# Cross attention on Trainium2: the projections of the next chunk among the maximum passes of this one

## The chip, the cores and the metric

The program runs on one core of a Trainium2 chip. The metric is device time in microseconds (us) of one execution. Engines: TensorE (PE, matmuls; PEld is its weight load), VectorE (DVE), ScalarE (ACT), GpSimd (POOL) and SyncE (SP, which issues DMAs). Each has its own queue and works it off in order; semaphores tie them together.

## What is computed

Three layers stand one behind the other, each added to x: cross attention, self attention, a switched feed-forward. The change touches only the first one:

```
x   = layernorm(x)                        # 16 batches x 64 tokens x 256
q   = x @ Wq.T ; k = ctx @ Wk.T ; v = ctx @ Wv.T   # ctx: 16 x 1601 x 256, 16 heads of 16
s   = q k' + rel_bias[bucket(key - query)]         # differs only for the first 256 keys
s   = where(mask, s, -1e9)
out = softmax(s) v @ Wo.T ; x = x + out
```

## The kernel before

`prologue` makes the normed x, q and the tables. `cross_attention` then runs one long software pipeline over 16 batches x 13 key tiles (`NKT` = 13; a tile is 128 keys, the last one 65). A step of it, tile slot g (from `FIRST` on; negative ones are the lead-in), belongs to tile t = g mod 13 of batch g // 13. In it PE issues the scores of the tile (`pe_scores`, L436 and L437, keys on the partitions, into one of two halves of psS), then the first half of the slot's uses, then the values of the tile before (`pe_values`, L448, into psO), then the other half of the uses. ScalarE makes exp of each tile (L497); for t = 0 and 1 VectorE first adds the near bias (L540). At t = 1 VectorE copies the sums of the batch before out of psO (`dve_copy_out`, L546, sem o_copied), and the values of tile 0 wait for that.

The uses prepare batch j while the scores of batch j - 1 run. The keys of a batch come in four chunks (`CHUNKS`: 2, 4, 4 and 3 tiles; 256, 512, 512 and 322 columns). A use is written (j, c, kind, i):

- K i (i = 0, 1): the keys of chunk c, six matmuls (L393; high and low parts). ScalarE copies the bank in two pieces (L473, kHL), VectorE subtracts in two pieces for the low part (L509, sem k_lo).
- V i: the values of two tiles (the last one of one), six matmuls a tile (L400); ScalarE copies them (L479, sem v_out).
- A p (p = 0 to 7): the maximum pass of head pair p over the chunk, one matmul (L406) and one reduction of VectorE (L516, sem maxed). It reads the keys that K has written: A 0 to 3 those of K 0, A 4 to 7 those of K 1.
- S 0 and 1: the shift rows. VectorE reduces all maxima of the batch to cm (L521), PE turns it (L411), ScalarE puts it into q2 (L486, sem shift_out), which the scores of batch j need.
- D (denominators, L415, VectorE's reciprocal L524) and, for odd batches, Y (output projection, L419): put into slots t = 2 and t = 4.

All uses share a ring of three banks of psW, in the order of the list `order`: use n waits until use n - 3 has been read, whatever kind either is:

```
def bank(n):
    return psW[:, n % 3, :]
...
        if n >= 3:
            pe.wait_ge(*bank_read(n - 3))
```

`uses_of(j)` lists the uses of a batch, each with a share of time, and the shares spread them over 13 slots that start two tiles (`LEAD`) before batch j - 1. ScalarE, VectorE and PE go through `slots[g]` in the same order. Behind the slot with K 0 of a chunk (`splits`), ScalarE splits the next chunk of ctx into cH, POOL makes cL (L552, sem ctx_lo), and SP loads the chunk after that. POOL also builds mneg and near (at g + 8 a multiple of 13), qh (g + 5) and q2 (g - 1) of a batch at fixed slots.

Of the kernel before, what the change touches and what calls it, by code (L numbers as in the profile page):

```python
# [18 lines left out]
B, TQ, DM = 16, 64, 256  # L19
# [7 lines left out]
NKT = len(KTILES)  # L27
CHUNKS = [(0, 1), (2, 3, 4, 5), (6, 7, 8, 9), (10, 11, 12)]
NC = len(CHUNKS)
CSPAN = [(KTILES[c[0]][0], sum(KTILES[t][1] for t in c)) for c in CHUNKS]  # L30
# [242 lines left out]
def cross_attention(nc, d, s, sb, sem):  # L273
# [4 lines left out]
    ctx, V, x1 = s["ctx"], s["V"], s["x1"]  # L278
    HG = 4
    PAIRS = H // 2  # L280
    PTR, QR, K2R, LEAD = 3, 3, 3, 2
# [29 lines left out]
    s_full, near_added, exp_out, pv_done = sem("s_full"), sem("near_added"), sem("exp_out"), sem("pv_done")  # L311
    o_copied, o_norm = sem("o_copied"), sem("o_norm")

    def uses_of(j):

        for c in range(NC):
            yield (j, c, "K", 0), 1.3
            yield (j, c, "V", 0), 1.0
            yield from (((j, c, "A", p), 0.8) for p in range(2))
            yield (j, c, "K", 1), 1.3  # L320
            yield from (((j, c, "A", p), 0.8) for p in range(2, 4))
            if len(CHUNKS[c]) > 2:
                yield (j, c, "V", 1), 1.0
            yield from (((j, c, "A", p), 0.8) for p in range(4, PAIRS))
        yield from (((j, 0, "S", i), 0.6) for i in range(2))

    FIRST, LAST = -NKT - LEAD, NKT * B + 5
    slots = {g: [] for g in range(FIRST, LAST + 1)}
    for j in range(B):
        listed = list(uses_of(j))  # L330
        whole, done = sum(share for _, share in listed), 0.0
        for use, share in listed:
            slots[NKT * (j - 1) - LEAD + int(NKT * done / whole)].append(use)
            done += share
    for b in range(B):
        slots[NKT * (b + 1) + 2].insert(0, (b, 0, "D", 0))
        if b % 2:
# [17 lines left out]
    def at_least(eng, sm, value):  # L355
        if value > 0:
            eng.wait_ge(sm, value)

    def groups(c):
        return [CHUNKS[c][0:2], CHUNKS[c][2:]]  # L360

    def width(c):
        return CSPAN[c][1] + CSPAN[c][1] % 2
# [1297 lines left out]
```

## Time and profile before

| | us |
|---|---|
| median of 3 runs | 1577.3 (1574.9 to 1577.52) |
| profiled execution | 1571.0 |
| its span in the trace | 1569.2 |
| first maximum pass | 67.3 |
| first scores of batch 0 | 115.4 |
| last exp of the cross attention starts | 956.2 |

PE is busy for 87% of the span, VectorE for 61%, ScalarE for 49% and POOL for 41%. From the first scores on the loop repeats itself batch by batch. The rest of the program, behind some 958 us, is not touched by the change.

How such rows are read: a row of the timeline has the start and the duration in us, the engine, the line, the operation and out<-in; in brackets the idle time of the engine before it and what ended it. PE's matmuls overlap, so their pitch (start to start) tells the rate and not the duration.

### The profile page before, as it was taken

How to read it: one execution, taken by the hardware profiler on the slowest of the kernel's cores; microseconds unless marked ns; L12 is line 12 of the kernel's file. 1: busy time of each engine (PE TensorE's matmuls, PEld its weight loads, DVE VectorE, ACT ScalarE, POOL GpSimd, SP SyncE). 2: the span in 40 equal slices, each digit the busy share in tenths (PEclk: the TensorE clock that was granted, in tenths of full speed). 3: DMA queues.
4: the chain of work that ended last, by engine and by line, in shares of the span. 5: the costliest groups of instructions: out<-in, count | busy, mean ns of one | idle time of the engine just before them, and what ended most of it. 6: DMA issues, size and time to landing. Idle time of an engine off the chain costs nothing. (4 is left out here: it accounts for less than half of the span.)

```text
span 1569.2 us, 34961 instructions
## 1 busy us (share of the span) xinstructions
PE 1367.1 (87%) x14106; PEld 1110.2 (71%) x14106; DVE 964.1 (61%) x2456; ACT 764.4 (49%) x1285; POOL 647.7 (41%) x514
## 2 busy tenths in 40 slices
PE   4579899989989998998999896755889999999997
PEld 2467778778777877877787774433777777777775
DVE  5465655665665566566656552275596766766767
ACT  0135555555555555555555553244563444444443
POOL 1343243323424232342333200274325777777764
PEclk9689999999999999999999997887999999999999
DMA  2312332222223222222322213200001111011000
GB/s 68 113 48 66 72 86 55 70 71 67 58 67 85 60 66 72 67 57 70 84 57 67 58 37 128 94 1 1 0 2 54 54 55 54 1 54 54 1 1 28
DMA packets 69761, 86.47 MB, mean 55 GB/s; under 512 B 18801, under 2 KB 57313, under 8 KB 68193
## 3 DMA queue, kind: packets, MB, share of 16 engines
q1 hardware_dynamic: 69600, 84.25, 19.1%
q8 instruction: 112, 1.84, 0.5%
q14 instruction: 49, 0.39, 0.1%
HBM read 54.85 MB, written 3.15 MB: 37 GB/s over the span
## 5 line engine op out<-in xcount | busy, mean ns | idle before, releaser
L552 POOL TENSOR_TENSOR cL<-ctx,cH 128x512 fp32r<-128x512 f32 (+1 forms) x64 | 121.5, 1899 | 590.4 <-ACT cH L460 590.4
L497 ACT ACTIVATE pT<-psS,mcols 128x1024 f32<-128x1024 f32 (+1 forms) x208 | 250.8, 1206 | 208.5 <-PE psS L437 139.7
L516 DVE CUSTOM_DVE_ANT_0 psW<-psW,mneg 128x512 f32<-128x512 f32 (+1 forms) x384 | 234.5, 646 | 107.3 <-PE psW L406 105.4
L509 DVE TENSOR_TENSOR kHL<-psW,kHL 64x512 fp32r<-64x512 f32 (+2 forms) x256 | 146.6, 573 | 192.3 <-ACT kHL L473 187.9
L436 PE MATMUL psS<-qh,kHL 128*128 128x256 f32 (+1 forms) x832 | 210.1, 286 | 0.0
L437 PE MATMUL psS<-q,k 128*128 128x256 f32 (+1 forms) x832 | 206.9, 281 | 0.0
L406 PE MATMUL psW<-kHL,qh 128*128 128x512 f32 (+2 forms) x512 | 171.8, 384 | 23.1 <-DVE kHL L509 14.2
L1388 ACT ACTIVATE f_part<-f_psU,f_gate 128x256 f32<-128x256 f32 x256 | 107.3, 471 | 162.1 <-PE f_psU L1506 162.1
L1347 POOL TENSOR_TENSOR f_acc<-f_acc,f_part 128x512 f32<-128x512 f32 x128 | 165.3, 1291 | 31.2 <-ACT f_part L1388 31.0
L473 ACT ACTIVATE kHL<-psW 64x512 fp32r<-64x512 f32 (+2 forms) x256 | 127.2, 497 | 78.5 <-PE psW L393 74.3
L1405 DVE SCALAR_TENSOR_TENSOR f_vh<-f_psV,f_gate,f_vh 128x128 f32<-128x128 f32 x448 | 155.0, 346 | 7.4 <-PE f_psV L1478 0.5
L436 PEld LDWEIGHTS psS<-qh,kHL 128*128 128x128 f32 (+1 forms) x832 | 154.4, 186 | 4.8
L437 PEld LDWEIGHTS psS<-q,k 128*128 128x128 f32 (+1 forms) x832 | 154.0, 185 | 4.0
L448 PE MATMUL psO<-pT,V 128*17 128x64 f32 x6656 | 133.4, 220 | 18.8 <-DVE oT L546 18.0
L400 PE MATMUL psW<-wH,cH 128*128 128x256 f32 (+1 forms) x416 | 124.6, 300 | 26.4 <-DVE kHL L509 26.4
L448 PEld LDWEIGHTS psO<-pT,V 128*17 128x17 f32 x6656 | 97.7, 97 | 66.4 <-issue 47.2
L406 PEld LDWEIGHTS psW<-kHL,qh 128*128 128x128 f32 x512 | 86.9, 191 | 45.6 <-DVE kHL L509 17.0
L400 PE MATMUL psW<-wL,cH 128*128 128x256 f32 (+1 forms) x416 | 118.1, 284 | 0.0
L400 PE MATMUL psW<-wH,cL 128*128 128x256 f32 (+1 forms) x416 | 117.8, 283 | 0.0
L393 PE MATMUL psW<-cH,wH 128*128 128x512 f32 (+2 forms) x256 | 98.2, 384 | 18.1 <-DVE mx L516 9.2
L1478 PE MATMUL f_psV<-f_vH,f_xH 128*128 128x512 f32 x256 | 107.2, 419 | 3.1 <-PEq L1069 3.1
L479 ACT ACTIVATE V<-psW 128x512 f32<-128x512 f32 (+1 forms) x112 | 63.4, 566 | 91.4 <-PE psW L400 89.5
(207 smaller groups left out, 2958.1 us busy)
## 6 DMA issues: line engine op xcount, KB each, us to landing
k<-kHL SPq DMA_DIRECT2D x192, 128.0 KB, 2.4
ctx<-in_ctxT SPq DMA_DIRECT2D x32, 512.0 KB, 4.4
vraw<-in_vw SPq DMA_DIRECT2D x8, 1024.0 KB, 5.1
oraw<-in_ow SPq DMA_DIRECT2D x8, 1024.0 KB, 7.2
ctx<-in_ctxT SPq DMA_DIRECT2D x16, 321.0 KB, 3.3
ctx<-in_ctxT SPq DMA_DIRECT2D x16, 256.0 KB, 3.5
m<-in_mask SPq DMA_DIRECT2D x16, 200.1 KB, 3.7
q_store<-qD SPq DMA_DIRECT2D x1, 2048.0 KB, 6.4
```

The lines of the kernel that those rows point to most:

```text
L400: mm = pe.matmul(bank(n)[0:kw, z * DM:z * DM + DM], a[:, r, k, a0:a0 + kw], b[:, 1, k, :], start=(q == 0), stop=(q == len(prods) - 1))
L406: mm = pe.matmul(bank(n)[:, 0:w], qh[:, j % QR, i // 2, (i % 2) * P:(i % 2) * P + P], kHL[par][:, i // 2, k0:k0 + w], start=True, stop=True)
L436: pe.matmul(o, kHL[b % 2][:, h, a:a + kw], qh[:, b % QR, h, :], start=True, stop=False, skip_group_check=True)
L437: mm = pe.matmul(o, k2[:, at, h, col:col + kw], q2[:, b % 2, h, :], start=False, stop=True, skip_group_check=True)
L448: mm = pe.matmul(psO[r:r + DK + 1, x * TQ:x * TQ + TQ], V[b % 2][0:kw, t, h, :], pT[0:kw, g % PTR, h * TQ:h * TQ + TQ], start=(t == 0 and ...
L473: act.activation(kHL[par][rows, 2 * i + g, k0:k0 + w], bank(n)[rows, 0:w], ACT.Copy).then_inc(k_hi, 1)
L497: act.activation(pT[0:kw, g % PTR, :], psS[0:kw, g % 2, :], ACT.Exp, bias=s["mcols"][0:kw, 1, t, b:b + 1], scale=s["mcols"][0:kw, 0, t, b: ...
L509: v.tensor_tensor(kHL[par][other, 2 * i + g, k0:k0 + w], bank(n)[rows, 0:w], kHL[par][rows, 2 * i + g, k0:k0 + w].bitcast(F32), ALU.subtra ...
L516: v.tensor_tensor_reduce(bank(n)[:, 0:w], bank(n)[:, 0:w], bias, 1.0, -3e38, ALU.add, ALU.max, mx[:, par, i, c:c + 1]).then_inc(maxed, 1)
L552: pool.tensor_tensor(cL[:, x % 2, :, 0:w], ctx[:, x % 2, :, 0:w], cH[:, x % 2, :, 0:w].bitcast(F32), ALU.subtract)\
L1347: pool.tensor_tensor(acc[:, t, :, :], acc[:, t, :, :], part[:, x, :, :], ALU.add).then_inc(acc_step, 1)
L1405: v.scalar_tensor_tensor(out=vh[:, r, :], in0=src, scalar=gate_of(h, t, 0, e), in1=vh[:, r, :], op0=ALU.mult, op1=ALU.add).then_inc(v_step, 1)
```

## The change

The list of uses no longer starts anew with each batch. `use_stream` makes one stream over all 64 chunks: the K and V uses of chunk n + 1 stand one at a time before pairs of maximum passes of chunk n (K 0, A A, V 0, A A, K 1, A A, V 1, A A). The S uses of a batch stand behind the first pair of maxima of the next batch. The shares are new (they depend on the width), they are spread over the slots as one stream, counted so that the first maximum stands at slot -15 as before, and `FIRST` is six slots earlier, with room for the projections ahead of it. `groups` is only moved. D and Y keep their slots, and all waits are those of before.

```diff
-    def uses_of(j):
-
-        for c in range(NC):
-            yield (j, c, "K", 0), 1.3
-            yield (j, c, "V", 0), 1.0
-            yield from (((j, c, "A", p), 0.8) for p in range(2))
-            yield (j, c, "K", 1), 1.3
-            yield from (((j, c, "A", p), 0.8) for p in range(2, 4))
-            if len(CHUNKS[c]) > 2:
-                yield (j, c, "V", 1), 1.0
-            yield from (((j, c, "A", p), 0.8) for p in range(4, PAIRS))
-        yield from (((j, 0, "S", i), 0.6) for i in range(2))
-
-    FIRST, LAST = -NKT - LEAD, NKT * B + 5
+    def use_stream():
+
+
+        def projections(x):
+            j, c = divmod(x, NC)
+            for i in range(2):
+                yield (j, c, "K", i), 0.35 + 1.4 * CSPAN[c][1] / 512
+                if i < len(groups(c)) and groups(c)[i]:
+                    yield (j, c, "V", i), 0.35 + 0.7 * len(groups(c)[i])
+        yield from projections(0)
+        rows = []
+        for x in range(B * NC):
+            j, c = divmod(x, NC)
+            maxima = [((j, c, "A", p), 0.35 + 0.23 * CSPAN[c][1] / 512) for p in range(PAIRS)]
+            others = list(projections(x + 1)) if x + 1 < B * NC else []
+            for n in range(4):
+                yield from others[n:n + 1]
+                yield from maxima[2 * n:2 * n + 2]
+                if n == 0:
+                    yield from rows
+                    rows = []
+            if c == NC - 1:
+                rows = [((j, 0, "S", i), 0.7) for i in range(2)]
+        yield from rows
+
+    FIRST, LAST = -NKT - LEAD - 6, NKT * B + 5
```

Lines behind the change are numbered 12 higher in the changed kernel. What stands in PE's queue, with the semaphores that a row waits for:

First place, tile t = 1 of batch 6. Before, V (L400, of which the last two matmuls are shown) and a maximum (L406) stand ahead of the values (L448) of tile 0:

```order
L400 MATMUL psW<-wL,cH 128x256
L400 MATMUL psW<-wH,cL 128x256
L406 MATMUL psW<-kHL,qh 128x512 [waits qh_ready,k_lo,maxed]
L448 MATMUL psO<-pT,V 17x64 [waits o_copied,exp_out]
L448 MATMUL psO<-pT,V 17x64 x15
L406 MATMUL psW<-kHL,qh 128x512 [waits k_lo]
L436 MATMUL psS<-qh,kHL 128x256 [waits exp_out,k2_in1]
```

In the changed kernel the same values (now L460) have the scores and two maxima (L418) ahead of them, and V (L412) behind:

```order
L449 MATMUL psS<-q,k 128x256
L418 MATMUL psW<-kHL,qh 128x512 [waits qh_ready,k_lo,maxed]
L418 MATMUL psW<-kHL,qh 128x512 [waits maxed]
L460 MATMUL psO<-pT,V 17x64 [waits o_copied,exp_out]
L460 MATMUL psO<-pT,V 17x64 x15
L412 MATMUL psW<-wH,cH 128x256 [waits k_lo]
```

V has moved from ahead of the wait on o_copied to behind it.

Second place, the end of tile t = 12 of batch 5. Before, K of chunk 0 (256 columns) is followed by maxima of the same chunk, the last of which waits for the keys (k_lo):

```order
L393 MATMUL psW<-cH,wL 128x256
L406 MATMUL psW<-kHL,qh 128x256 [waits maxed]
L448 MATMUL psO<-pT,V 17x64 [waits exp_out]
L448 MATMUL psO<-pT,V 17x64 x15
L406 MATMUL psW<-kHL,qh 128x256 [waits maxed]
L406 MATMUL psW<-kHL,qh 128x256 [waits qh_ready,k_lo]
```

In the changed kernel K belongs to chunk 1 (L405, 512 columns), the maxima between to chunk 0, and V is the third use behind K:

```order
L405 MATMUL psW<-cH,wL 128x512
L418 MATMUL psW<-kHL,qh 128x256 [waits qh_ready,k_lo,maxed]
L460 MATMUL psO<-pT,V 17x64 [waits exp_out]
L460 MATMUL psO<-pT,V 17x64 x15
L418 MATMUL psW<-kHL,qh 128x256 [waits maxed]
L412 MATMUL psW<-wH,cH 128x256 [waits k_lo]
```

The wait on k_lo has moved from a maximum to the V use, where it stands for K's bank.

Third place, tile t = 10 of the changed kernel, where the first S use (L423) now stands; before, both S uses followed maxima at the end of t = 10:

```order
L405 MATMUL psW<-cH,wL 128x512
L418 MATMUL psW<-kHL,qh 128x256 [waits qh_ready,k_lo,maxed]
L460 MATMUL psO<-pT,V 17x64 [waits exp_out]
L460 MATMUL psO<-pT,V 17x64 x15
L418 MATMUL psW<-kHL,qh 128x256 [waits maxed]
L423 MATMUL psW<-identr,cm 128x128 [waits cm_ready,k_lo]
L423 MATMUL psW<-identr,cm 128x128 x3
```

S waits for cm and for the bank of the K use three before it.

The uses of one period of the changed kernel, in PE's order ("|" marks the values of the tile before), are: t = 9: K A A | A A; 10: K A | A S; 11: S V | A A; 12: K A | A V; 0: A A | K; 1: A A | V; 2: D A | A K; 3: A A | V; 4: A A | K A (with Y first in every second batch); 5: A V | A A; 6: K A | A V; 7: A A | K A; 8: A V | A A. Before: 9: A V | A A; 10: A A | S S; 11: K V | A A; 12: K A | A A; 0: A A | A K; 1: V A | A; 2: D K A | A V; 3: A A | A A; 4: K V | A (with Y first in every second batch); 5: A K | A A; 6: V A | A A; 7: A K | V; 8: A A | K A.

## Rows read from the trace of the kernel before

**Rows 1.** The page: busy time, share of the span, instructions.

```profile
PE 1367.1 (87%) x14106; PEld 1110.2 (71%) x14106; DVE 964.1 (61%) x2456; ACT 764.4 (49%) x1285; POOL 647.7 (41%) x514
```

**Rows 2.** Busy time by stretch; last columns: TensorE's granted clock, DMA share, GB/s.

```profile
389.15:443.03 53.88, 48.98 (x689) 42.09 (x689) 32.99 (x87) 31.40 (x42) 18.51 (x12) 1.00 0.27 69
443.03:498.65 55.62, 50.83 (x697) 43.52 (x697) 33.85 (x89) 31.41 (x42) 18.91 (x12) 1.00 0.26 67
67.30:115.40 48.10, 37.24 (x177) 29.64 (x177) 29.57 (x88) 17.82 (x32) 19.91 (x13) 0.85 0.21 52
881.20:928.80 47.60, 43.67 (x589) 37.08 (x588) 31.03 (x80) 24.85 (x32) 6.28 (x3) 1.00 0.15 38
```

**Rows 3.** Waits in 389.15 to 443.03: us in total, times, longest.

```profile
PEld psW L400 <- DVE kHL L509: 2.0, 2, 1.4
PE psW L406 <- DVE kHL L509: 1.7, 2, 0.9
...
PE psO L448 <- DVE oT L546: 1.2, 1, 1.2
...
PE psW L411 <- DVE cm L521: 0.7, 1, 0.7
```

**Rows 4.** Timeline, tiles 0 to 2 of batch 5.

```profile
393.31 0.40 PE L393 MATMUL psW<-cH,wL 128*128 128x512 f32 x1
393.55 0.28 PE L436 MATMUL psS<-qh,kHL 128*128 128x256 f32 x1
...
393.75 1.21 ACT L473 ACTIVATE kHL<-psW 64x512 fp32r<-64x512 f32 x2 [0.84 <-PE psW L393]
...
394.37 1.41 DVE L509 TENSOR_TENSOR kHL<-psW,kHL 64x512 fp32r<-64x512 f32 x2 [1.61 <-ACT kHL L473]
...
395.81 1.23 DVE L540 TENSOR_TENSOR psS<-psS,dT 128x1024 f32<-128x1024 f32 x1
395.81 0.28 PE L400 MATMUL psW<-wH,cL 128*128 128x256 f32 x1
395.93 0.42 PE L406 MATMUL psW<-kHL,qh 128*128 128x512 f32 x1
...
396.95 0.41 DVE L546 COPY oT<-psO 128x256 f32<-128x256 f32 x1
...
397.51 0.64 PE L448 MATMUL psO<-pT,V 128*17 128x64 f32 x32 [1.16 <-DVE oT L546]
...
398.08 0.50 PE L406 MATMUL psW<-kHL,qh 128*128 128x512 f32 x1
...
399.37 0.59 PE L415 MATMUL psW<-oT,den_rows 128*128 128x256 f32 x2
...
400.00 1.76 DVE L524 RECIPROCAL oR<-psW 128x256 f32<-128x256 f32 x1 [0.62 <-PE psW L415]
```

**Rows 5.** Timeline of the lead-in: POOL, PE and VectorE.

```profile
67.14 2.36 POOL L552 TENSOR_TENSOR cL<-ctx,cH 128x1024 fp32r<-128x1024 f32 x1
...
73.02 0.63 PE L393 MATMUL psW<-cL,wH 128*128 128x512 f32 x1
73.45 0.63 PE L393 MATMUL psW<-cH,wL 128*128 128x512 f32 x1
...
77.88 0.70 DVE L516 CUSTOM_DVE_ANT_0 psW<-psW,mneg 128x512 f32<-128x512 f32 x1 [0.61 <-PE psW L406]
...
89.74 0.70 DVE L516 CUSTOM_DVE_ANT_0 psW<-psW,mneg 128x512 f32<-128x512 f32 x1 [0.61 <-PE psW L406]
```

**Rows 6.** VectorE by form, 391.7 to 501.2: busy, mean ns of one, idle before.

```profile
L516 DVE CUSTOM_DVE_ANT_0 psW<-psW,mneg 128x321 f32<-128x321 f32 x16 | 7.6, 515 | 5.9 <-PE psW L406 5.8
...
L509 DVE TENSOR_TENSOR kHL<-psW,kHL 64x322 fp32r<-64x322 f32 x8 | 3.9, 491 | 3.9 <-ACT kHL L473 3.8
```

**Rows 7.** Timeline of POOL: the next batch's qb and qh.

```profile
427.57 2.33 POOL L569 TENSOR_TENSOR qb<-qs,head_rows 128x256 f32<-128x256 f32 x4
429.97 1.04 POOL L575 CAST qh<-qb 128x1024 fp32r<-128x1024 f32 x1
```

More of the change, by code:

```diff
@@ L312, in cross_attention, with groups @@
     o_copied, o_norm = sem("o_copied"), sem("o_norm")
-    def uses_of(j):
-        for c in range(NC):
-            yield (j, c, "K", 0), 1.3
-            yield (j, c, "V", 0), 1.0
-            yield from (((j, c, "A", p), 0.8) for p in range(2))
-            yield (j, c, "K", 1), 1.3
-            yield from (((j, c, "A", p), 0.8) for p in range(2, 4))
-            if len(CHUNKS[c]) > 2:
-                yield (j, c, "V", 1), 1.0
-            yield from (((j, c, "A", p), 0.8) for p in range(4, PAIRS))
-        yield from (((j, 0, "S", i), 0.6) for i in range(2))
-    FIRST, LAST = -NKT - LEAD, NKT * B + 5
-    slots = {g: [] for g in range(FIRST, LAST + 1)}
[L329 to L334, printed above, removed]
+    def groups(c):
+        return [CHUNKS[c][0:2], CHUNKS[c][2:]]
+    def use_stream():
[21 more added lines that the diff above has]
+    FIRST, LAST = -NKT - LEAD - 6, NKT * B + 5
+    slots = {g: [] for g in range(FIRST, LAST + 1)}
+    listed = list(use_stream())
+    whole = sum(share for _, share in listed) / B
+    done = -sum(share for _, share in listed[:listed.index(next(x for x in listed if x[0][2] == "A"))])
+    for use, share in listed:
+        slots[math.floor(NKT * done / whole) - NKT - LEAD].append(use)
+        done += share
     for b in range(B):
@@ L357, in at_least @@
             eng.wait_ge(sm, value)
-    def groups(c):
-        return [CHUNKS[c][0:2], CHUNKS[c][2:]]
     def width(c):
```

## The prediction, as it was put on record

> **What bounds the kernel now.** I read the page first: TensorE (PE) is busy for 87% of the span, VectorE 61%, ScalarE 49% [rows 1]. So PE's queue sets the time, and the question is where it stands still. Next the busy time by stretch [rows 2]. The attention loop of batches 1 to 13 is periodic: a batch takes 53.9 us (389.15 to 443.03), and 55.6 us where a Y use falls into it (every second one), both at the full clock, 2.4 GHz.
>
> How much of the 53.9 is work of PE? The issue pitches stand in the timeline [rows 4]: a K matmul of 512 columns is followed 0.24 us later by the next, a 256-column one 0.12 later, the values of a tile take 0.57 (397.51 to 398.08). Per batch that is 24 K matmuls (6 a use, two uses a chunk; 0.12, 0.23, 0.23 and 0.15 by the chunk's width) 8.7 us, 78 V matmuls 9.2, 32 maxima 5.8, 104 score matmuls 12.3, 13 tiles of values 7.4, the S and D uses 1.2: 44.6, and 0.17 a tile for the joints between uses, 2.2 in all. Sum 46.8, so PE stands still for 7.1 us of 53.9. The list of waits names most of it [rows 3]: V uses held by the keys' subtract 1.5 to 2.0, maxima held by it 1.7, the values of tile 0 held by the copy-out of the batch before 1.2 and S held by cm 0.7. This is latency of the ring of three banks of psW, not load of an engine.
>
> **What a K use holds.** Its bank is free when VectorE's second subtract is done. By [rows 4]: last matmul 393.31, ScalarE's first copy 393.75, subtracts 394.37 to 395.78. That is 2.47 us after the last matmul began and 2.24 after its issue (0.23). The third use behind a K use needs this bank, so the uses and scores between must fill 2.24 us, or PE waits. With 322 columns (a subtract takes 491 ns in place of some 700, [rows 6]) it is 1.75.
>
> **The change, part by part.** Work is neither added nor taken away; order and places change. I use the tile t (0 to 12) of a batch as the clock; at each tile PE issues scores (1.05 us with the joint), the first half of the listed uses, the values of the tile before, then the other half.
>
> Taken away: a maximum that stands just behind the K use whose keys it reads. In the kernel before this is the wait of the fourth maximum of chunk 0 at t = 12 (0.9, [rows 3]); also the K use right behind D at t = 2 no longer queues its subtract behind VectorE's reciprocal, and S no longer waits for cm (0.7), which now has three uses of room. Together that gives back 3 to 4 us of the 7.1.
>
> Put in its place: short maxima now stand between K and the third use behind it. Tile by tile, with the order shown ahead:
> - t = 12: K (512), maximum, values, maximum, V. Cover 0.12 + 0.57 + 0.12 = 0.8 against 2.24: V waits 1.4.
> - t = 10: K (512), maximum, values, maximum, S. The same cover: S waits 1.4.
> - t = 9: scores, K (256), two maxima, values, two maxima. K's copies wait for the tile's exp. The same pattern stands at t = 12 before and cost 1.0; here one more maximum stands behind it, whose bank comes free when VectorE has done the maximum after K, 0.5 later (515 ns, [rows 6]): 1.5.
> - t = 6: K (322), maximum, values, maximum, V. Cover 1.03 against 1.75 and 0.2 for the exp in ScalarE's way: 0.9.
> - t = 1: before, the values of tile 0 had scores, V (1.42) and a maximum ahead of them, and started 3.96 after the scores (393.55 to 397.51): subtract of the K use at the end of t = 0, then near add (395.81), copy-out (396.95), each in VectorE's order. The chain stays, since t = 0 ends in K again (2.24, 0.1 for an exp in ScalarE's way, 1.14, 0.56: 4.05). But V now stands behind the values, so only 1.5 us of scores and maxima cover it: wait 2.5 in place of 1.2. Behind that wait stand V, all of t = 2 and its D.
> - t = 2: D, maximum, values, maximum, K. D's bank is free when the reciprocal ends, 2.4 us after D began (399.37 to 401.76); cover 1.25: K waits 1.15.
> - the other seven tiles: K at the end of a tile, with the next tile's scores and two maxima as cover (2.1 against 2.24), about 0.4 in all.
> Sum 1.4 + 1.4 + 1.5 + 0.9 + 2.5 + 1.15 + 0.4 = 9.25, against 7.1. A batch takes 46.8 + 9.25 = 56.05: **2.15 us longer**. Batch 0 has no copy-out and no D, so it gains and loses about nothing; 13 batches give 28 us.
>
> I made the same walk over t = 0, 1 and 2 of the kernel before, as a test of it: 4.3, 4.8 and 6.75 us where the trace has 4.40, 4.87 and 6.82. It is short by about 0.1 a tile, so its error is at most some 1 us a batch, on the side of slower.
>
> **The lead-in** (before the first scores) is 48.1 us before, from the first maximum (67.3) to the first scores [rows 2]. Now PE has K of chunk 1 ahead of the first maximum, and waits for cL (67.14 + 2.36 = 69.5, [rows 5]); six matmuls at the lower clock, 0.43 each (73.02 to 73.45), bring the first maximum to 72.1. From there all of batch 0's chunks pass (a chunk of 512 columns took 11.9 us before, first maximum to first maximum, 77.88 to 89.74; with K, two maxima, wait 1.8, V, two maxima, wait 0.5, twice, it is 12.1), 41.5 us with the narrow ones, and then S and half a chunk more than before: K (512) twice, V twice, six maxima and their waits, 11.5. Scores begin near 125.1 in place of 115.4: **9.7 us later**. Of this 5.7 is PE work that is now missing at the other end: the last tiles with uses, t = 0 to 11 of batch 14, took 47.6 [rows 2] and by the same walk take 42.5: **5.1 us less**.
>
> Sum: 28 + 9.7 - 5.1 = 32.6. On the profiled execution's own 1571.0 that is 1603.6; the median of the runs shown is 1577.3, 0.4% above it, so the forecast is 1610.
>
> **Other queues that are moved past.** ScalarE's split of a chunk follows the K use of the chunk before, now some three tiles earlier relative to its use; POOL's lo part takes 2.36 and has three tiles (over 9 us). POOL builds qh of the next batch behind the split of its chunk 1: ScalarE's two steps of some 0.9 each, then 2.36, 2.33 and 1.04 [rows 7], so ready 7.5 us after the first K use of the batch, while the first maximum comes 10.5 after it. That is cover of 3 us; gone, it would cost the missing part each batch. SP's key copies and loads are bounded by the same counts as before and run four tiles ahead. I cost these at nothing.
>
> **A rule beside the row.** In steady state the clock is 1.00, in the lead-in, where PE waits more often, 0.85 [rows 2]. The Trainium skill, TensorE: Matmul & The Clock Gate, section A second HAM failure mode: psum-queue depth-cycling, says that cycling through PSUM banks with many small idle times between groups of matmuls can make the clock swing between its two levels. By that rule this change could cost more than its waits. The trace agrees so far only in the lead-in.
>
> **The rivals.**
> 1. *Clock.* The waits at t = 9 to 2 (8 us of 32) bring PE to the lower level again and again. For: the lead-in's 0.85. Against: the kernel before stands still for 7.1 us a batch and keeps 1.00. Price: with 0.85 the 46.8 us of work take 55, of which the waits swallow about half: 4 us a batch, 55 in all, 1665.
> 2. *The cover is enough: faster.* The waits behind K at t = 6, 10 and 12 would be those of a covered K (0.2) in place of 1.4, 1.4 and 0.9. For: the maxima's own wait for keys does vanish. Against: it takes a bank free 0.9 us after K's issue, and the rows say 2.24. Then 9.25 - 3.1 = 6.15, 0.95 less than now: 13 x 0.95 = 12 less, 4.6 more at the ends, 1570. It decides at about 6.75 us of waits a batch: below that the change gains.
> 3. *Half of it.* VectorE and ScalarE overlap better than the walk has it, or maxima clear faster: waits 7.6 to 8: 1577 + 6 to 12 + 4.6, 1588 to 1594.
> 4. *The lead-in absorbs its extra work* (it is bound by POOL's chain and not by banks): 9.7 falls to 3: 1603, inside the range.
>
> **How the numbers follow.** Forecast as walked 0.75; rival 1 0.05; rival 2 0.08; rival 3 0.09, of which 0.04 under 1592; no measurable change 0.03. The range 1591 to 1624 holds the forecast with 1 us a batch to either side (13) and the lead-in's bounds (3 to 12), and leaves out 0.05 above and about 0.14 below. About 0.2% is what a measurement of this kernel can tell from no change. Faster by more than that 0.09, within 0.04, slower 0.87.
>
> **What would show it.** Right: the batch period of the scores 56 us (57.8 with Y) in place of 53.9 (55.6); the values of tile 0 held by oT for 2.5 in place of 1.2; V and S uses held by the subtract (kHL) three times a batch with 0.9 to 1.4; no wait on cm; first scores near 125. Wrong: a period at or under 53.5, K-to-V waits under 0.5, a clock under 1.00 between the first scores and the last, or a wait on qh or cL on PE.

## The result, and the profile after

| | before | after |
|---|---|---|
| median of the runs beside one another | 1576.1 | 1641.4 |
| ratio, with its 95% interval | | 1.0418 (1.0391 to 1.0445) |
| profiled execution | 1571.0 | 1644.0 |
| its span | 1569.2 | 1642.2 |
| first scores of batch 0 | 115.4 | 133.6 |
| from the first scores of batch 0 to those of batch 14 | 765.8 | 817.1 |

The change makes the kernel 65 us slower. Forecast were 1610, 33 us slower, with a range up to 1624: the direction is right, the size is half of what came, and the range missed it. The busy line of the page and TensorE's clock in its 40 slices, to be read beside [rows 1]:

```profile
PE 1395.8 (85%) x14106; PEld 1124.9 (68%) x14106; DVE 959.2 (58%) x2456; ACT 769.3 (47%) x1285; POOL 648.4 (39%) x514
...
PEclk9699999999999999999999999689798999999999
```

The same number of instructions, 85% in place of 87%: PE stands still more. But its busy time also grew, by 28.7 us, with not one instruction more: matmuls ran slower. The busy time by stretch shows both. The columns are the stretch, its length, then the busy time of PE, PEld, DVE, ACT and POOL, TensorE's granted clock, DMA share and GB/s. First the lead-in, batches 0 to 13, the tiles t = 0 to 10 of batch 14, then batches 5, 6 and 7, and a stretch inside tile t = 1 of batch 6:

```profile
67.30:133.56 66.26, 43.62 (x209) 34.72 (x209) 34.19 (x99) 21.11 (x37) 26.31 (x19) 0.85 0.22 56
133.56:950.69 817.13, 714.93 (x9648) 605.45 (x9647) 459.94 (x1213) 445.14 (x589) 262.09 (x168) 0.98 0.25 63
950.69:996.99 46.30, 40.89 (x553) 34.35 (x551) 26.17 (x68) 20.94 (x27) 3.87 (x2) 0.93 0.11 26
422.49:479.44 56.95, 49.52 (x691) 41.72 (x689) 32.71 (x86) 31.72 (x42) 18.54 (x12) 1.00 0.25 65
479.44:539.60 60.16, 52.66 (x698) 44.70 (x697) 33.45 (x88) 31.73 (x42) 18.89 (x12) 0.97 0.23 62
539.60:598.06 58.46, 51.03 (x691) 43.18 (x689) 32.70 (x86) 31.74 (x42) 18.54 (x12) 0.97 0.25 64
486.90:490.30 3.40, 3.40 (x44) 3.21 (x39) 1.05 (x4) 0.71 (x1) 2.04 (x1) 0.50 0.55 155
```

Batch 5 takes 56.95 in place of 53.88 [rows 2], at a clock of 1.00. Batch 7 has the same work and takes 58.46 at 0.97, batch 6 (with Y) 60.16 at 0.97. The last row is the cause of these two: for 3.4 us the granted clock is 0.50, which is 1.2 GHz. Nine of the batches 1 to 13 have one such stretch (a drop of the clock, in what follows), each beginning in tile t = 1, and three more come behind them, at 957.9 (tile t = 1 of batch 14), 992.1 and 1005.7. Before, the loop had 1.00 throughout from batch 1 on.

The waits of batch 5 (422.5 to 479.4; us in total, times, longest), those of TensorE's queues:

```profile
PEld psW L412 <- DVE kHL L521: 3.4, 5, 1.3
...
PE psO L460 <- DVE oT L558: 2.4, 1, 2.4
PE psW L412 <- DVE kHL L521: 1.9, 3, 1.1
...
PEld psW L423 <- DVE kHL L521: 1.3, 1, 1.3
PEld psW L418 <- DVE kHL L521: 1.1, 1, 1.1
PE psW L423 <- DVE kHL L521: 1.1, 1, 1.1
PE psW L418 <- DVE kHL L521: 1.0, 1, 1.0
PEld psW L405 <- DVE oR L536: 0.9, 1, 0.9
```

Against [rows 3]: the wait on oT has doubled (1.2 to 2.4), S (L423) no longer waits for cm but 1.1 for the bank of a K use, the K use behind D waits for the reciprocal (oR), and V (L412) waits behind K five times. PE and PEld rows of one line are the same stops seen from two queues and are not added.

The timeline of the changed kernel: a piece of the lead-in, the V use at the end of t = 12, and tile t = 1 with the start of t = 2 of batch 6. Start, duration, engine, line, operation, in brackets the idle time before:

```profile
72.90 0.76 PE L405 MATMUL psW<-cH,wH 128*128 128x512 f32 x1 [6.08 <-POOL cL L564]
...
75.59 0.63 PE L418 MATMUL psW<-kHL,qh 128*128 128x256 f32 x2
77.92 0.58 PE L412 MATMUL psW<-wH,cH 128*128 128x256 f32 x1 [1.70 <-DVE kHL L521]
...
477.90 0.39 PE L412 MATMUL psW<-wH,cH 128*128 128x256 f32 x1 [1.12 <-DVE kHL L521]
...
483.75 0.62 PE L418 MATMUL psW<-kHL,qh 128*128 128x512 f32 x2
...
485.08 1.23 DVE L552 TENSOR_TENSOR psS<-psS,dT 128x1024 f32<-128x1024 f32 x1
...
486.22 0.41 DVE L558 COPY oT<-psO 128x256 f32<-128x256 f32 x1
...
486.78 1.01 PE L460 MATMUL psO<-pT,V 128*17 128x64 f32 x32 [2.41 <-DVE oT L558]
...
488.11 0.41 PE L412 MATMUL psW<-wL,cH 128*128 128x256 f32 x1
...
488.32 0.41 PE L412 MATMUL psW<-wH,cL 128*128 128x256 f32 x1
...
493.76 0.43 DVE L540 TENSOR_TENSOR oN<-oT,oR 128x256 f32<-128x256 f32 x1
...
493.78 0.50 PE L405 MATMUL psW<-cH,wH 128*128 128x512 f32 x1 [0.62 <-DVE oR L536]
```

In t = 1 the two maxima end PE's cover at 484.4, and PE stands still for 2.41 us, until the near add (L552) and the copy-out (L558) are through. Then the V matmuls follow one another at 0.21 us (488.11 to 488.32) in place of the 0.12 of the kernel before: V, which was the cover of this wait, now stands behind it and runs at the lower clock.

**Where the 73 us of the two profiled executions went** (1571.0 to 1644.0), with the filled kernel of experiment 2, whose loop has the same waits and no drop of the clock, as the dividing line:

| | forecast | measured |
|---|---|---|
| waits, batches 0 to 13 (765.8 to 804.4 in experiment 2) | +28 | +38.6 |
| clock, batches 0 to 13 (804.4 to 817.1) | 0 | +12.8 |
| lead-in, from the first cL to the first scores (58.7 to 73.6) | +9.7 | +14.9 |
| batch 14 to the end of the attention, without the drops | -5.1 | -2.6 |
| two drops of the clock there (7.53 for 6.08; 3.68 for 2.15) | 0 | +3.0 |
| ahead of the first cL on POOL (56.8 to 60.0) | 0 | +3.3 |
| the untouched rest behind the attention | 0 | +3.2 |

Batch 0 of experiment 2 is 0.6 longer than that of the change, because the lower clock of its lead-in reaches into it; so up to 0.6 of the first line belongs to the second. The drop at 1005.7 made no tile longer. The last two lines are scatter: the work ahead of the first cL and behind the attention is untouched, and in the kernels below that cL begins anywhere between 57.3 and 60.7, and the rest takes 611.8 to 616.9 us (614.3 before, 617.4 in the change). The medians differ by 65.

### The profile page after: what moved, and what is told of

Same layout as the page of the kernel before. It is cut to its first block and busy times, and to the rows that moved or that the text cites. A ratio compares the mean times of both kernels' runs of the same rounds, so it can differ in the third digit from the quotient of the medians.

```text
span 1642.2 us, 34961 instructions
## 1 busy us (share of the span) xinstructions
PE 1395.8 (85%) x14106; PEld 1124.9 (68%) x14106; DVE 959.2 (58%) x2456; ACT 769.3 (47%) x1285; POOL 648.4 (39%) x514
## 5 line engine op out<-in xcount | busy, mean ns | idle before, releaser
L448 PE MATMUL psS<-qh,kHL 128*128 128x256 f32 (+1 forms) x832 | 213.4, 289 | 0.0
L449 PE MATMUL psS<-q,k 128*128 128x256 f32 (+1 forms) x832 | 210.8, 285 | 0.0
L418 PE MATMUL psW<-kHL,qh 128*128 128x512 f32 (+2 forms) x512 | 170.9, 382 | 17.5 <-DVE kHL L521 14.5
L412 PE MATMUL psW<-wH,cH 128*128 128x256 f32 (+1 forms) x416 | 132.9, 319 | 43.9 <-DVE kHL L521 40.0
L460 PE MATMUL psO<-pT,V 128*17 128x64 f32 x6656 | 135.5, 223 | 36.3 <-DVE oT L558 35.5
L448 PEld LDWEIGHTS psS<-qh,kHL 128*128 128x128 f32 (+1 forms) x832 | 158.1, 190 | 3.7 <-issue 0.2
L460 PEld LDWEIGHTS psO<-pT,V 128*17 128x17 f32 x6656 | 99.4, 98 | 88.4 <-issue 69.5
L449 PEld LDWEIGHTS psS<-q,k 128*128 128x128 f32 (+1 forms) x832 | 157.5, 189 | 2.7
L412 PEld LDWEIGHTS psW<-wH,cH 128*128 128x128 f32 (+1 forms) x416 | 82.3, 198 | 66.6 <-DVE kHL L521 64.8
L412 PE MATMUL psW<-wH,cL 128*128 128x256 f32 (+1 forms) x416 | 123.0, 296 | 0.0
L412 PE MATMUL psW<-wL,cH 128*128 128x256 f32 (+1 forms) x416 | 122.7, 295 | 0.0
L405 PE MATMUL psW<-cH,wH 128*128 128x512 f32 (+2 forms) x256 | 97.8, 382 | 25.6 <-POOL cL L564 15.0
L418 PEld LDWEIGHTS psW<-kHL,qh 128*128 128x128 f32 x512 | 87.7, 191 | 38.0 <-DVE kHL L521 17.2
```

What stands on the lines that cost most here:

```text
L412: mm = pe.matmul(bank(n)[0:kw, z * DM:z * DM + DM], a[:, r, k, a0:a0 + kw], b[:, 1, k, :], start=(q == 0), stop=(q == len(prods) - 1))
L418: mm = pe.matmul(bank(n)[:, 0:w], qh[:, j % QR, i // 2, (i % 2) * P:(i % 2) * P + P], kHL[par][:, i // 2, k0:k0 + w], start=True, stop=True)
L448: pe.matmul(o, kHL[b % 2][:, h, a:a + kw], qh[:, b % QR, h, :], start=True, stop=False, skip_group_check=True)
L449: mm = pe.matmul(o, k2[:, at, h, col:col + kw], q2[:, b % 2, h, :], start=False, stop=True, skip_group_check=True)
L460: mm = pe.matmul(psO[r:r + DK + 1, x * TQ:x * TQ + TQ], V[b % 2][0:kw, t, h, :], pT[0:kw, g % PTR, h * TQ:h * TQ + TQ], start=(t == 0 and ...
```

## The experiments

All ran three or more rounds beside the kernel before, which had a median of 1572.3 to 1573.5 there and 1576.1 beside the change. A difference between medians of two groups of runs is therefore good to some 4 us; the ratios are free of that. Where a count of waits a batch is given, it is made as told in the section on the prediction. "Period" is the time from the scores of tile 0 of one batch to the next, for a batch without Y.

**1. V ahead of the wait.** At t = 1 all uses stand ahead of the values of tile 0, so V covers the wait on the copy-out again.

```diff
-                half = (len(slots[g]) + 1) // 2
+                half = len(slots[g]) if batch_tile(g)[1] == 1 else (len(slots[g]) + 1) // 2
```

> The changed kernel with one thing different: at t = 1 PE issues all uses ahead of the values of tile 0, so V stands in front of the wait on the copy-out and not behind it. Theory (order at t = 1 costs the wait, and the wait costs the clock): the wait of the values on oT falls from 2.4 to about 1.0 us a batch, t = 1 takes 4.7 instead of 6.1, and the clock drops at t = 1 (in ten of fourteen batches, about 1.5 us each) vanish with it: 1641 - 14 x 1.4 - 15 = about 1606. Rival (the clock drops come from the whole stretch t = 9 to 2 with its many waits, not from this one): the drops stay, 1621. Second rival (the chain near add, copy-out sets the pace whatever PE does meanwhile): V only moves the wait elsewhere, 1635 to 1641.

Measured 1604.1, ratio 1.0192 (1.0166 to 1.0219). Tile t = 1 takes 4.56 in place of 6.08, the period is 55.5, and the clock stays at 1.00 in every batch:

```profile
411.51:467.03 55.52, 49.81 (x691) 41.80 (x689) 32.73 (x86) 31.60 (x42) 18.56 (x12) 1.00 0.25 67
```

(Busy time by stretch, the columns as above.) The place of one V use per batch is worth 37 us: 1.5 us of wait in 14 batches, and the clock with it.

**2. The same wait, filled.** Twelve matmuls whose result is overwritten by V run inside the wait of t = 1. They compute nothing that is used.

```diff
+                rest = [u for u in slots[g][half:] if u[2] == "V"]
+                if batch_tile(g)[1] == 1 and is_slot(g) and g > NKT and rest:
+                    n, r = place[rest[0]], (rest[0][0] * NC + rest[0][1]) % 2
+                    pe.wait_ge(*bank_read(n - 3))
+                    for _ in range(12):
+                        pe.matmul(bank(n)[:, 0:DM], cH[:, r, 0, 0:P], HI[:, 1, 0, :], start=True, stop=True)
```

> The changed kernel with 12 extra matmuls of 256 columns (1.4 us at full clock, result overwritten by the V use that owns the bank) inside the wait of t = 1, behind the two maxima. They add work and take no wait away. Theory (the idle 2.4 us is what lets the clock drop): the granted clock is 1.00 between first and last scores, the wait on oT shrinks only by the filling, t = 1 always takes 6.1 and the kernel gets faster by the drops alone, 10 x 1.5: 1626. Rival (the drops have another cause, the density over a longer stretch or none in this place): drops stay, 1641 or slower.

Measured 1626.8, ratio 1.0333 (1.0304 to 1.0362). Busy time of one batch and of batches 0 to 13:

```profile
418.78:475.72 56.94, 51.20 (x703) 43.19 (x702) 32.73 (x86) 31.73 (x42) 18.57 (x12) 1.00 0.24 66
133.71:938.06 804.35, 723.95 (x9803) 612.35 (x9803) 460.20 (x1213) 445.12 (x589) 262.71 (x168) 1.00 0.25 64
```

The kernel does more and is 14.6 us faster (1641.4 to 1626.8; 13 us by the ratios). Tile t = 1 takes 6.10 in each of batches 1 to 13: the values of tile 0 start no earlier, but no drop follows. So the drops come from PE's standing still there, not from the load of the chip, and they cost 13 to 15 us in all.

**3. The shift rows late, in the old order.** The kernel before, with S one slot later, at the end of t = 11.

```diff
+    for g in range(LAST - 1, FIRST - 1, -1):
+        rows = [use for use in slots[g] if use[2] == "S"]
+        slots[g] = [use for use in slots[g] if use[2] != "S"]
+        slots[g + 1] += rows
```

> The kernel before with one part of the change alone: the two S uses of a batch stand at the end of t = 11 (behind K, V and two maxima of the next batch) instead of t = 10. Theory: this part is a gain, the wait on cm (0.7) and the one of the second S use vanish, 0.7 a batch, 15 batches: 1576 - 10 = 1566, and the loss lies wholly in where K and V stand. Rival (S takes a bank that the maxima of t = 12 wait for, through ScalarE behind exp): no change, 1576, or up to 5 slower.

Measured 1582.9, ratio 1.0068 (1.0047 to 1.0089): slower, and the expectation missed. Tiles t = 10 to 12 take 2.0, 5.6 and 4.5, in sum 12.1, in place of 11.65. The waits of one period (390.8 to 445.2) show what took the place of the wait on cm:

```profile
PE psW L410 <- DVE kHL L513: 2.9, 2, 1.5
```

S behind K takes the ring's third bank, and the maxima of t = 12 now wait 1.5 and 1.4 for keys; the earlier stop for cm had let the keys get ahead. The lower clock also comes up four times in single batches.

**4. K and V in pairs.** The sequence of the change, but K V stand together ahead of four maxima in place of one at a time ahead of two.

```diff
-                yield from others[n:n + 1]
+                yield from others[n:n + 2] if n % 2 == 0 else []
```

> The changed kernel with K and V of the next chunk in pairs (K V, four maxima, K V, four maxima) instead of one at a time between pairs of maxima. Theory (the cover of K's bank decides): V's 1.42 us now stands between K and the third use, the waits of 1.2 to 1.4 at t = 6, 10 and 12 go to about 0.2, the K use that the near add of t = 1 waits behind comes earlier so that the wait on oT falls from 2.4 to about 1.2, and the clock drops vanish: a batch takes 52 to 53 instead of 58.9, the whole 1545 to 1565, faster than the kernel before. Rival (next chunk's projections among the maxima cost in themselves, since VectorE's subtract stands in the way of maxima): waits move to maxima, 1600 to 1630.

Measured 1537.2, ratio 0.9763 (0.9736 to 0.9791), better than expected. The period is 51.66, 2.2 below the kernel before, at a clock of 1.00. Its waits (381.3 to 432.9), TensorE's queues:

```profile
PE psO L460 <- DVE oT L558: 1.3, 1, 1.3
...
PEld psW L423 <- ACT V L491: 0.9, 1, 0.9
...
PEld psW L418 <- DVE kHL L521: 0.3, 1, 0.3
```

Not one V or S use waits for the subtract. The third use behind a K is now a maximum, with V (1.42 us) and another maximum ahead of it; what is late next is S behind V (ScalarE's copy, 0.9) and the copy-out (1.3).

**5. The pace alone.** The change's way of spreading the uses over the tiles, with the sequence of the kernel before: own projections, S right behind the maxima.

```diff
-        yield from projections(0)
...
-            others = list(projections(x + 1)) if x + 1 < B * NC else []
-            for n in range(4):
-                yield from others[n:n + 1]
-                yield from maxima[2 * n:2 * n + 2]
-                if n == 0:
-                    yield from rows
-                    rows = []
+            own = dict((use[2:], (use, share)) for use, share in projections(x))
+            yield own["K", 0]
+            yield own["V", 0]
+            yield from maxima[0:2]
+            yield own["K", 1]
+            yield from maxima[2:4]
+            if ("V", 1) in own:
+                yield own["V", 1]
+            yield from maxima[4:]
             if c == NC - 1:
-                rows = [((j, 0, "S", i), 0.7) for i in range(2)]
-        yield from rows
+                yield from (((j, 0, "S", i), 0.7) for i in range(2))
```

> The other part of the change alone: the sequence of uses is that of the kernel before (each chunk's own projections among its own maxima, S right behind the last maximum), but paced over the tiles as the changed kernel does it (one stream, the new shares). What this shifts is in which tile a use falls. Theory (what stands beside what within a tile decides, not whose projections they are): K ends t = 0 and V stands behind the values of tile 0 again, so t = 1 costs 6.1 as in the changed kernel, and K (322 columns) has only two maxima and the values as cover at t = 8: 1595 to 1605. Rival (the order among the chunks is what costs): 1572 to 1580 as before.

Measured 1644.3, ratio 1.0454 (1.0436 to 1.0471), far above the number expected. The old sequence in new places loses as much as the change does. The waits of one period (412.0 to 471.2):

```profile
PE psO L460 <- DVE oT L558: 2.4, 1, 2.4
...
PEld psW L405 <- ACT V L491: 1.8, 1, 1.8
...
PEld psW L423 <- DVE mx L528: 1.3, 1, 1.3
...
PE psW L423 <- DVE cm L533: 1.1, 1, 1.1
```

The same 2.4 at t = 1, the wait on cm as before, and fourteen drops of the clock in batches 0 to 13.

**6. The change with S early**, right behind the last maximum.

```diff
-                if n == 0:
-                    yield from rows
-                    rows = []
             if c == NC - 1:
-                rows = [((j, 0, "S", i), 0.7) for i in range(2)]
-        yield from rows
+                yield from (((j, 0, "S", i), 0.7) for i in range(2))
```

> The changed kernel with its S part undone: the S uses stand right behind the last maximum of the batch and not behind two more maxima. Theory (every third use behind a K use of 512 columns waits some 1.3 whatever it is; S has no price of its own beside cm): the wait of S for K's bank at t = 10 goes, a wait for cm of 0.7 comes back, K to V at t = 10 and 11 gets the scores as cover: 56.4 a batch instead of 56.9, 1634. Rival (S late is a gain of its own, as the change means it): 1650, or slower than the changed kernel by 0.7 a batch and more.

Measured 1652.4, ratio 1.0502 (1.0486 to 1.0518). It was expected to gain and loses 11 us more. Tiles t = 9 to 11 take 13.8 in place of 13.5, and PE's lower clock comes more often, twice for 6.8 us. Inside the changed sequence late shift rows are a gain, in the old one (experiment 3) a loss.

**7 to 9. What pairs still leave.** All three start from experiment 4. In 7 the S uses stand behind the second pair of maxima of the next batch in place of the first (`if n == 1:`). In 8 the projections of chunk 0, which has one V, are K K V.

```diff
+            group = {0: others[0:2], 2: others[2:4]}
+            if len(others) == 3:
+                group = {0: [others[0], others[2], others[1]]}
             for n in range(4):
-                yield from others[n:n + 1]
+                yield from group.get(n, [])
```

9 has both.

> K and V in pairs (run e4_kv_pairs, 1537) with the S uses one pair of maxima later, where they stand at t = 11 behind maxima and not behind V. There S waited 0.7 to 0.9 for V's bank (ScalarE was in exp) and K waited 0.4 to 0.6 for S's. Theory: these waits go or shrink, 0.8 a batch: 1526. Rival (S holds its bank as long as any other copy of ScalarE and only passes the wait on to V at t = 12): 1535 to 1539.

> K and V in pairs, and for chunk 0 (which has one V use only) the three projections in a row K K V. In run e4_kv_pairs the second K of chunk 0 had three maxima behind it, and the third waited for its bank at t = 9 (t = 9 took 4.25 where its work is 3.35). Theory (cover of a K bank): with V behind it the wait at t = 9 goes, 0.8 a batch: 1526. Rival (eight maxima in a row then wait for VectorE, 0.45 each, by as much as was won): 1535 to 1539.

> K and V in pairs with both changes of the last two runs: S one pair of maxima later (was worth 12.7 us by itself) and K K V for chunk 0 (6.5 by itself, 0.4 a batch). Theory (they lie at different tiles, t = 10 to 12 and t = 7 to 9, and add up): 1524.5 - 6 = 1518. Rival (VectorE has the longer run of maxima still ahead of it when S needs cm): 1524 to 1528.

Measured 1524.5 (0.9691, 0.9676 to 0.9705), 1530.7 (0.9734, 0.9719 to 0.9748) and 1520.5 (0.9661, 0.9641 to 0.9681). From experiment 4 with a period of 51.66, S one pair later takes 0.7 a batch, K K V 0.4, and both together give 50.55. Number 8 was expected at 1526, 11 us below experiment 4, and gained 6.5.

**10. The change, moved.** The sequence is untouched; the whole stream stands 0.8 shares later against the tiles, less than one K use.

```diff
-    done = -sum(share for _, share in listed[:listed.index(next(x for x in listed if x[0][2] == "A"))])
+    done = -sum(share for _, share in listed[:listed.index(next(x for x in listed if x[0][2] == "A"))]) + 0.8
```

> The changed kernel with its sequence of uses untouched, one K or V at a time between pairs of maxima; only the whole stream stands 0.8 share later against the tiles (a quarter of a tile), so that t = 0 has V instead of K at its end and t = 1 has K ahead of the values of tile 0. Theory (the price is which use falls in which tile): no subtract stands ahead of the near add at t = 1, the wait on oT goes from 2.4 to under 0.3, K has scores as cover at t = 6, 9 and 10, new waits of 1.2 at t = 1 (V for K) and 0.9 at t = 0; 7 us of waits a batch instead of 10, no clock drops: 1580 to 1592. Rival (the sequence itself costs, one at a time): above 1620.

Measured 1595.9, ratio 1.0136 (1.0121 to 1.0151): 45 us of the 65 are gone, with the stream's own order untouched; only where scores, values, D and Y fall in it is different. At t = 1 the V use still waits for K, whose subtract stands behind the near add and the copy-out in VectorE's queue, and eight drops of the clock are left in batches 0 to 13. The expectation had none and 1580 to 1592, so it missed by 4 us. Its timeline:

```profile
411.23 0.41 DVE L558 COPY oT<-psO 128x256 f32<-128x256 f32 x1
...
414.59 0.38 PE L412 MATMUL psW<-wH,cH 128*128 128x256 f32 x1 [1.73 <-DVE kHL L521]
...
419.21 1.76 DVE L536 RECIPROCAL oR<-psW 128x256 f32<-128x256 f32 x1 [3.24 <-PE psW L427]
...
419.92 2.37 POOL L592 TENSOR_TENSOR q<-qb,qh 128x1024 fp32r<-128x1024 f32 x1
...
421.00 1.57 DVE L540 TENSOR_TENSOR oN<-oT,oR 128x256 f32<-128x256 f32 x1
```

A drop follows the stop that ends at 414.59 (busy time by stretch, the columns as above):

```profile
415.20:418.60 3.40, 3.40 (x19) 3.40 (x18) 0.77 (x4) 1.23 (x2) 0.20 (x1) 0.50 0.02 5
```

**11 and 12. The best order, moved.** Experiment 9 with the stream 0.8 earlier (`+ -0.8` at the end of the same line) and 2.4 later (`+ 2.4`).

> Run e9 with the stream 0.8 share earlier: K starts t = 0 and three maxima instead of two stand ahead of the values of tile 0; K closes t = 1, V follows D. Theory: 0.2 to 0.5 a batch less wait at t = 1: 1513 to 1518. Rival (K at the end of t = 1 has its subtract behind the copy-out and four maxima, so that a maximum of t = 2 waits 1 us): 1525 to 1535.

> Run e9 with the stream 2.4 shares later (three quarters of a tile): no K at t = 0 at all, K of 512 columns ahead of the values of tile 0 at t = 1, V behind them. Theory (the near add at t = 1 then starts with the scores): the wait on oT goes from 1.3 to 0.4, but five maxima and the reciprocal of D meet at t = 2 and K there waits 1.3 for them: even with e9 within 5 us, 1513 to 1523. Rival (t = 2 becomes bound by VectorE): 1530 or more.

Number 11 measured **1510.8, ratio 0.9599 (0.9585 to 0.9613)**: 4.0% faster than the kernel before and the fastest of all. Its busy time of one batch and of batches 0 to 13:

```profile
371.83:421.78 49.95, 48.78 (x690) 41.64 (x689) 32.60 (x86) 31.42 (x43) 18.52 (x12) 1.00 0.29 73
119.39:828.41 709.02, 692.17 (x9647) 591.93 (x9647) 459.19 (x1215) 440.76 (x589) 262.13 (x168) 1.00 0.29 72
```

PE is busy for 48.8 of 49.95 us, and its matmuls still wait for 1.9 us a batch (8.8 in the change), so little is left to gain by order. Number 12 measured 1587.1, ratio 1.0079 (1.0063 to 1.0096): the expectation missed by 64 us or more. Its tile t = 2 takes 9.4 to 9.7 in place of 5.0 in experiment 9, with a drop of the clock in each of batches 1 to 13. The timeline there, and behind it the stretch with the drop:

```profile
401.13 1.76 DVE L539 RECIPROCAL oR<-psW 128x256 f32<-128x256 f32 x1 [0.92 <-PE psW L430]
...
402.58 2.35 POOL L595 TENSOR_TENSOR q<-qb,qh 128x1024 fp32r<-128x1024 f32 x1
...
402.92 2.28 DVE L543 TENSOR_TENSOR oN<-oT,oR 128x256 f32<-128x256 f32 x1
...
402.94 0.50 PE L421 MATMUL psW<-kHL,qh 128*128 128x512 f32 x1 [0.81 <-DVE oR L539]
...
405.93 0.49 PE L421 MATMUL psW<-kHL,qh 128*128 128x512 f32 x1 [2.48 <-DVE mx L531]
```

```profile
407.00:410.40 3.40, 3.40 (x13) 2.92 (x12) 1.35 (x5) 1.13 (x2) 0.00 (x0) 0.51 0.00 0
```

The maxima behind D have VectorE as their reader, and VectorE is held for 4 us by the reciprocal and by oN, which takes 2.28 here and 0.43 in the changed kernel. PE waits 2.48 for a bank, and the lower clock follows. The last oN of this same kernel has no step of POOL beside it:

```profile
975.39 0.42 DVE L543 TENSOR_TENSOR oN<-oT,oR 128x256 f32<-128x256 f32 x1
```

## Why the prediction missed its range

The direction and the places of the waits were right. Two steps failed. The clock, put at nothing in the sum and at 0.05 as rival 1, cost 12.8 us in the loop, 3.0 behind it and most of the 5 us by which the lead-in was short. And the work of PE, put at 46.8 us a batch, is 48.1: what was missing there had been counted as waits of the kernel before, so the rise of the waits came out too small, 28 us for 38.6.

**What bounds the kernel, and the sign.** Right for the larger part of the loss, which is latency of the three banks. No wait on cm, qh or cL is left in the loop, ScalarE, POOL and SP cost nothing, as predicted.

**The walk, tile by tile.** Its waits hold. Counted over all matmuls of PE in batch 5, a wait is the gap to the next matmul less the pitch and less the 0.1 us that an ordinary change from one use to the next, or from the first matmul of a use to its second, takes. Measured and forecast: V at t = 12 1.3 (1.4), S at t = 10 1.3 (1.4), the maxima at t = 9 1.4 (1.5), V at t = 6 0.8 (0.9), the values of tile 0 2.5 (2.5), t = 2 0.95 (1.15). The other seven tiles have 0.6 for 0.4: V at t = 3, 5 and 8 waits 0.2 each, although scores and two maxima stand ahead of it. The sum is 8.8 for 9.25. What failed is the number that this sum was set against: "0.17 a tile for the joints between uses, 2.2 in all. Sum 46.8, so PE stands still for 7.1 us". Counted in the same way the kernel before waits for 5.8 (the four waits of [rows 3] make 5.6), and what is no wait is 48.1 in both kernels. So 1.3 us a batch of ordinary gaps between uses had been taken for waits. The test on t = 0 to 2 of the kernel before had shown this lack, 0.1 a tile, "at most some 1 us a batch", and the forecast left it out of its sum. The period rose by 3.05 and not by 2.15, which over batches 0 to 13 is 38.6 in place of 28.

**The clock.** Rival 1 named it and gave it 0.05. Its reason against, "the kernel before stands still for 7.1 us a batch and keeps 1.00", counted the sum of the idle times. The runs show that the sum doesn't decide: experiment 1 has the longer period of the same work (55.5 against the 54.5 of experiment 10's batches without a drop) and keeps 1.00, while experiment 10 drops eight times; and experiment 2 keeps it with all of the change's waits but that at t = 1, which is filled. In the changed kernel it is one stop of 2.4 us that brings the drops. (That is no bound for others: experiment 3 had four drops in a loop whose longest stops on the subtract were 1.5.) The price was wrong the other way: not 0.85 and 55 us, but 0.98 over the loop and some 14 us. The range had no room for the clock at all; at the price measured since, some 15 us, its upper end would have been 1639, still just under the 1641. The Trainium skill, TensorE: Matmul & The Clock Gate, section A second HAM failure mode: psum-queue depth-cycling, says that frequent small idle times between groups of matmuls, while PSUM banks are cycled, make the clock swing. The trace agrees in that the clock swings; many small ones were not what did it, as experiment 2 keeps all of them at 1.00. Why batches 1, 5, 9 and 13, with the same stop, have no drop stays open.

**The lead-in.** "9.7 us later" measured 14.9. The first maximum came as walked: 75.59, less the 3.25 by which all starts later, is 72.3 for 72.1. From there it took 58.0 in place of 53.0. The walk had put the lower clock on six matmuls ahead of the first maximum and run everything behind at the full one. The stretches from the first maximum of chunk 0 to that of chunk 1, and from there to that of chunk 2, show what that missed:

```profile
75.59:91.51 15.92, 11.81 (x46) 9.79 (x45) 6.25 (x20) 4.62 (x7) 2.38 (x1) 0.63 0.14 31
91.51:103.31 11.80, 8.02 (x46) 6.04 (x44) 8.38 (x20) 4.31 (x7) 3.92 (x2) 1.00 0.15 44
```

At a clock of 1.00 a chunk of 512 columns takes 11.80, for 12.1 walked. Chunk 0 has narrower maxima and takes 15.92, at a clock of 0.63; in experiment 2, with the same order and a clock of 0.81, it takes 13.60. So some 4 of the missing 5 us lie in chunk 0, and its clock is what differs. The waits held: 1.70 in front of V at 77.92, for 1.8.

**The end.** "5.1 us less" was 2.6. The 47.6 that it compared ends with t = 10 and not 11, and the change's 46.30 for the same tiles holds 1.45 of clock: 44.9 where 42.5 was walked. In t = 8 of batch 14 (4.49 us) no K or V is left, and the S uses stand directly behind the last maxima, so that PE waits for cm there, which the walk did not have:

```profile
991.26 0.63 PE L423 MATMUL psW<-identr,cm 128*128 128x128 f32 x4 [1.25 <-DVE cm L533]
```

**Rivals 2 to 4** did not come true. Rival 2 said that the change gains below 6.75 us of waits a batch. Experiments 4, 7, 8, 9 and 11 did that, by another order.

**What the change lost by.** Neither the early projections nor the late shift rows. Experiment 5 shows the loss without them, experiment 10 shows 45 of the 65 us gone with both, experiments 4, 7, 8 and 9 show that the same idea with pairs gains 2.4 to 3.4%. What costs is where the uses fall: V behind the wait on oT (37 us, experiment 1), and one short maximum or two between a K use and the third use behind it (the change and experiment 4 are 104 us apart; that holds the clock, and part of the first 37 too).

## What to carry to other kernels

With a ring of n banks, list for every use that is slow to be read the work between it and the n-th use behind it, and give that gap the longest work there is; two projections together and then four maxima beat one and two here by 104 us, with the same work. A stream of uses and a periodic set of fixed steps (near add, copy-out, reciprocal) should be timed at several offsets: an offset of 0.8 shares changed the time by 45 us in one order and by 10 us in another, and one of 2.4 by 67. And an idle time that is one long stop on TensorE should be priced with the clock that follows it, and its neighbours put in front of it as cover.

## What the runs showed of the hardware

- The granted clock fell from 2.4 to 1.2 GHz for 3.4 us at a time, in the changed kernel just behind a stop of PE of 2.4 us in a queue that was otherwise busy, and in experiments 10 and 12 0.6 and 1.1 us behind stops of 1.7 and 2.5 (414.59 to 415.2, 405.93 to 407.0). Each drop in the changed kernel cost about 1.5 us (tile t = 1 of batch 14 takes 7.53 for 6.08). Twelve matmuls without use in that stop kept the clock up, and made the kernel 13 to 15 us faster than without them.
- VectorE's oN (two inputs in SBUF, 128 x 256) takes 0.43 us alone (493.76 above), 2.28 beside POOL's subtract for q2 in experiment 12 and 1.57 in experiment 10. In both it ends 0.2 to 0.3 after POOL's: 402.58 + 2.35 = 404.93 against 405.20, and 422.29 against 422.57. POOL's own time stays at the 2.35 to 2.4 that it has elsewhere. In each of batches 0 to 13 of both kernels oN ends 0.28 to 0.29 after POOL's subtract, whenever it began, and takes 1.1 to 2.3 us; its last two executions, with no such step of POOL beside them, take 0.42 in the same kernels (975.39 above). So oN ends only when POOL has finished. The Trainium skill, GPSIMD Engine Reference, section 1. Specifications, says that GpSimd's SBUF interfaces are shared with VectorE and that DVE instructions with two SBUF inputs contend for them; these rows agree. It is a price of moving steps on VectorE that no count of VectorE's instructions shows.
